# A fused decoder block on one core: small loads split by what waits for them, mix constants moved, call order relaid

## The chip, the cores and the metric

The kernel runs on one core of a Trainium2 chip. The time is device microseconds of one execution, from start to end on that core; the median of several executions stands for the kernel. One further execution was taken with the hardware profiler. All profile rows below come from that one, and "us" in them counts from the start of its span.

## The reference, cut to what matters

Sixteen sequences of 128 tokens with 256 channels go through three layers:

```python
# 1. attention (an RWKV block from an empty state), then its channel mix
h  = layer_norm(layer_norm(x)) * g + b;  hh = time_shift(h)          # hh[t] = h[t-1]
k, v, r = [(h * m + hh * (1 - m)) @ W.T for m, W in ((tm_mk, Wk), (tm_mv, Wv), (tm_mr, Wr))]
x1 = layer_norm(x) + sigmoid(r) * wkv(k, v, tm_first) @ Wo.T
h  = layer_norm(x1) * g2 + b2;  hh = time_shift(h)
kk = (h * cm_mk + hh * (1 - cm_mk)) @ Wkey.T                         # 256 -> 1024
x2 = x + x1 + sigmoid((h * cm_mr + hh * (1 - cm_mr)) @ Wcr.T) * (silu(kk) @ Wval.T)
# 2. cross attention: a WKV recurrence over 128 steps, keys from layer_norm(x2), values ctx
x3 = x2 + wkv_scan(w, u, layer_norm(x2), ctx)
# 3. mixture of experts on layer_norm(x3): 2 shared experts and the best 2 of 8
xf = layer_norm(x3);  score = sigmoid(xf @ w_router.T);  top2 = best two of score
out = x3 + shared(xf) + sum(weight * expert_e(xf) for e in top2)     # each: silu(g) * u, then down
```

The excerpt is a paraphrase: the reference spells out the helper functions, and the residual sums are written here as the kernel forms them. All inputs are float32.

## The kernel before

**Tiling.** The tokens are cut into eight items of two sequences (256 tokens). Every item goes through four families of calls, named by their first letter: `t_` (attention), `c_` (channel mix), `d_` (cross attention and the norm ahead of the experts) and `e_` (the two shared experts, in five steps of gate, up and down). `p_` prepares expert weights: each expert comes in four pieces of 480 KB (`raw`), which ACT rounds to float16 (`p_hi`) and VectorE subtracts from the original (`p_lo`), so that a pair of float16 matrices stands for the float32 one. Experts 0 and 1 of that numbering are the shared ones and stay on chip (`Ws`); the other eight go out to DRAM as pairs (`store_pair`) and come back whole (`load_weights`). `r_` routes: after every second item the scores of four token tiles are ranked, slots are counted with a matmul (`r_prefix`), and GpSimd scatters the rows to their experts (`r_scatter`, eight indirect DMAs). When all rows are scattered, 39 blocks of 128 rows run through the routed experts in a loop of their own (the routed half); what lies ahead of it is called the mixed half here.

**Order.** Each engine has one list of calls, written out by hand or by a planner, and runs it strictly in order; a call such as `t_k(3)` waits on semaphores for its inputs and then issues. SP's list holds the loads and stores, so a load whose buffer isn't free stops all loads behind it in the list. The lists of SP, GpSimd, ACT, VectorE and TensorE stand in the code one after another. In TensorE's list the float32 projections `t_k`, `t_v`, `t_r`, `t_o`, `c_kk(0..3)`, `c_cr`, `c_kv0`, `c_kv1` are eight matmuls each ("a float32 group"), and `e_g`, `e_u`, `e_down` twelve float16 matmuls each ("a shared group"). `t_turn`, `c_turn`, `d_turn`, `d_yT` and `d_xfT` are groups of four transposes.

**What ties calls together.** Turned attention input and attention output share one PSUM bank (`pF`), so `t_turn(i)` waits for `t_x1(i-1)`. The normalised x of an item (`t_xn`) is overwritten by the next, so it also waits for `t_x1(i-1)`. Four more PSUM banks rotate (`ring`); the table `BANK` gives each call its bank, and `take_bank` makes it wait until the bank's previous content is read. Only two buffers hold raw pieces: piece 3 is loaded to where piece 1 was, once `p_lo(1)` is done.

**The start.** SP's list begins with the first x, the channel-mix weights, ctx, the attention weights, the residual, the rest of the channel-mix weights, two expert pieces, and then `load_consts`. That call issues two small loads, the vectors (`vec`, 12 KB: gains, shifts, mix shares, w and u) and the router weights (`rw`, 8 KB), and both count up the semaphore `consts`. VectorE, after ten small memsets, waits for 32 there (L691), makes the mix constants (L693 to L698: one subtraction and eight products) and the row of w (L700), and only then begins its list with `t_stats(0)` (L704, L708). GpSimd turns the variance into a reciprocal square root, ACT normalises (L461, L474), TensorE transposes (L1066), and ACT writes the two parts of each mix (`t_parts`, L454 and L455), the first readers of the mix constants. ACT, too, waits for 32 on `consts` at its head. The router weights are read by `d_lg`, TensorE's logits matmul (L1148).

Of the kernel before, what the change touches and what calls it, by code (L numbers as in the profile page):

```python
# [15 lines left out]
ALU = mybir.AluOpType  # L16
# [56 lines left out]
def build(nc, x, ctx, vecs, attn_w, expert_w, router_w, out):  # L73
    with ExitStack() as held:
# [154 lines left out]
        def _(sp):  # L229
# [76 lines left out]
            zero_rows(6)(1); zero_rows(0)(1); load_residual_x(1); zero_rows(2)(1); zero_rows(5)(1); zero_rows(7)(1)  # L306
            zero_rows(3)(1); zero_rows(1)(1); zero_rows(4)(1); load_x_item(2); load_raw(0)(1); zero_rows(6)(2); load_raw(1)(1)
            zero_rows(0)(2); zero_rows(2)(2); zero_rows(5)(2); zero_rows(7)(2); zero_rows(3)(2); zero_rows(1)(2); zero_rows(4)(2)
            load_residual_x(2); load_x_item(3); zero_rows(6)(3); load_ctx(1); load_raw(2)(1); zero_rows(0)(3); zero_rows(2)(3)
            zero_rows(5)(3); zero_rows(7)(3); load_raw(3)(1); zero_rows(3)(3); zero_rows(1)(3); zero_rows(4)(3); load_x_item(4)  # L310
            load_raw(0)(2); load_residual_x(3); load_raw(1)(2); load_ctx(2); load_x_item(5); load_residual_x(4); load_raw(2)(2)
            store_pair(0)(2); load_raw(3)(2); store_pair(1)(2); load_raw(0)(3); store_pair(2)(2); load_raw(1)(3); store_pair(3)(2)
            load_ctx(3); load_x_item(6); store_base(0); load_raw(2)(3); store_pair(0)(3); load_raw(0)(4); store_pair(2)(3)
            load_raw(3)(3); store_pair(1)(3); load_residual_x(5); load_raw(2)(4); store_pair(0)(4); load_raw(1)(4)
# [17 lines left out]
        def _(pool):  # L332
# [111 lines left out]
        def _(act):  # L444
            act_fn = nc.scalar.activation
            act.wait_ge(S["consts"], 32)
# [185 lines left out]
            t_xn(0); t_hn(0); t_parts("k")(0); t_parts("v")(0); t_parts("r")(0); t_q(0); t_e(0); t_tanh(0); p_hi(0)(0); p_hi(1)(0)  # L632
            c_hn(0); c_parts("k")(0); c_parts("r")(0); c_silu(0)(0); c_silu(1)(0); c_tanh(0); c_silu(2)(0); c_silu(3)(0); t_xn(1)
            p_hi(2)(0); t_hn(1); p_hi(3)(0); t_parts("k")(1); t_parts("r")(1); t_parts("v")(1); d_hn(0); t_q(1); t_tanh(1); t_e(1)
            d_kT(0); d_relu2(0); d_relu1(0); d_exp2(0); d_exp1(0); t_xn(2); p_hi(0)(1); t_hn(2); c_hn(1); t_parts("k")(2)
            c_parts("k")(1); t_parts("r")(2); p_hi(1)(1); t_q(2); t_parts("v")(2); t_e(2); t_tanh(2); c_silu(0)(1)
            c_parts("r")(1); d_xf(0); c_silu(1)(1); c_silu(2)(1); c_silu(3)(1); d_xT(0); t_xn(3); d_xhi(0); c_tanh(1); c_hn(2)
            t_hn(3); p_hi(2)(1); t_parts("r")(3); t_parts("k")(3); t_parts("v")(3); t_tanh(3); c_parts("r")(2); d_hn(1); t_q(3)
            c_parts("k")(2); d_kT(1); t_e(3); c_tanh(2); p_hi(3)(1); d_relu1(1); d_relu2(1); d_exp1(1); d_exp2(1); c_silu(0)(2)
            p_hi(0)(2); c_silu(1)(2); e_silu(0)(0); c_silu(2)(2); t_xn(4); c_silu(3)(2); t_hn(4); e_silu(1)(0); e_hi(0)(0)  # L640
            c_hn(3); e_hi(1)(0); p_hi(1)(2); t_parts("r")(4); t_parts("k")(4); t_parts("v")(4); t_tanh(4); c_parts("k")(3)
            d_xf(1); e_silu(2)(0); c_parts("r")(3); d_xhi(1); d_xT(1); d_hn(2); e_hi(2)(0); e_silu(3)(0); r_exp(0); d_kT(2)
            e_hi(3)(0); t_q(4); c_tanh(3); t_e(4); e_silu(4)(0); c_silu(0)(3); p_hi(3)(2); p_hi(2)(2); d_relu2(2); d_relu1(2)
# [408 lines left out]
        def _(pe):  # L1052
# [70 lines left out]
            def c_kv1(i):  # L1123
                project_back(pC, Wval, C["s"], FC, [1]).then_inc(S["c_kv"], 1)
# [232 lines left out]
```

## Time and profile before

| | us |
|---|---|
| median of 3 runs | 711.24 (709.25 to 712.35) |
| the profiled execution | 711.27 |
| its span, first to last instruction | 709.5 |
| TensorE busy (87% of the span) | 614.6 |
| VectorE busy | 436.6 |
| ScalarE (ACT) busy | 400.6 |
| GpSimd busy | 188.6 |

The profiled execution stands at the median of the runs. Busy shares are means over stages with different limits, so the table says little about what a change at one place is worth; the stages have to be read one by one. A busy TensorE is not a TensorE at its peak, as its matmuls overlap and its clock is granted at one of two levels.

### The profile page before, as it was taken

Reading aid. Unit: us, or ns where it says so; the run is one execution under the profiler, and the core shown is the slowest. Engines: PE = TensorE matmul, PEld = TensorE weight load, DVE = VectorE, ACT = ScalarE, POOL = GpSimd, SP = SyncE. Lnnn points to the kernel's source line nnn. Section 1 sums busy time; section 2 is a strip of 40 time slices with the busy share of each in tenths; the row PEclk is TensorE's granted clock in tenths of the full one; section 3 lists DMA queues with packets and bytes.
Section 4 is the critical chain, followed back from the end, with each engine's and each line's share of the span. In section 5 each row is a group of like instructions: output and inputs, shape, how many; then the busy total and the mean of one; then the engine's idle time right before and its main releaser. Section 6 shows DMA issues by size and latency. Waiting matters only on the chain.

```text
span 709.5 us, 13690 instructions
## 1 busy us (share of the span) xinstructions
PE 614.6 (87%) x4120; PEld 492.6 (69%) x4121; DVE 436.6 (62%) x860; ACT 400.6 (56%) x701; POOL 188.6 (27%) x293
## 2 busy tenths in 40 slices
PE   0458659899999999999998788969999999999991
PEld 0336448778888888888887577736777766677770
DVE  0243494687888986976978787724555545555550
ACT  0545688997879877879496556213333333333330
POOL 0221122145252142320124201401223233322322
PEclk9979659999999999999999999989999999999997
DMA  9585373014265323674926945821332222233221
GB/s 334 212 297 181 141 229 136 32 60 127 68 204 183 101 71 91 222 207 158 347 59 198 378 195 204 288 66 38 49 50 45 45 46 50 46 47 50 45 31 23
DMA packets 39391, 94.98 MB, mean 134 GB/s; under 512 B 4400, under 2 KB 22576, under 8 KB 38960
## 3 DMA queue, kind: packets, MB, share of 16 engines
q1 hardware_dynamic: 32192, 85.01, 35.7%
q0 software_dynamic: 7152, 9.34, 8.0%
q8 instruction: 30, 0.49, 0.3%
q14 instruction: 17, 0.14, 0.1%
HBM read 50.26 MB, written 44.07 MB: 133 GB/s over the span
## 4 chain that ended last, share of the span: by engine, by line
PE 77%; issue 5%; DMA 4%; DVE 4%; POOL 4%; ACT 3%; SPq 1%; POOLq 0%; ACTq 0%; DVEq 0%
PE psum L1072 14%; PE psum L1169 12%; PE psum L1079 10%; PE psum L1220 9%; PE psum L1222 9%; PE psum L1221 9%; PE psum L1203 6%; PE psum L1245 3%; POOL rows L417 2%; PE psum L1066 2%; DMA rw<-router_w 2%; DMA rows<-xf,r_ix 1%; PE psum L1215 1%; DMA out<-m_y,m_to 1%; PE psum L1148 1%
## 5 line engine op out<-in xcount | busy, mean ns | idle before, releaser
L1169 PE MATMUL psum<-xhi,Ws 128*128 128x256 f16 x640 | 114.1, 274 | 9.3 <-DVE g_h L945 6.0
L1169 PE MATMUL psum<-xlo,Ws 128*128 128x256 f16 x320 | 87.8, 274 | 0.0
L1220 PE MATMUL psum<-W,m_xhi 128*128 x234 | 81.4, 348 | 1.1 <-DVE m_xlo L965 1.1
L1221 PE MATMUL psum<-W,m_xhi 128*128 x234 | 81.4, 348 | 0.0
L1222 PE MATMUL psum<-W,m_xlo 128*128 x234 | 81.4, 348 | 0.0
L426 POOL DMA_INDIRECT out<-m_y,m_to x39 | 61.1, 1566 | 70.3 <-DVE m_y L988 68.7
L1169 PEld LDWEIGHTS psum<-xhi,Ws 128*128 128x128 f16 x640 | 63.2, 99 | 18.7 <-issue 10.8
L630 ACT ACTIVATE m_hhi<-psum 128x640 f16<-128x640 f32 x39 | 27.5, 705 | 69.2 <-PE psum L1245 69.2
L1072 PE MATMUL psum<-c_mk_,aw_c 128*128 128x256 f32 x256 | 63.9, 398 | 3.0 <-issue 2.8
L981 DVE TENSOR_TENSOR m_hlo<-psum,m_hhi 128x640 f16<-128x640 f32 x39 | 32.2, 825 | 47.8 <-ACT m_hhi L630 47.8
L417 POOL DMA_INDIRECT rows<-xf,r_ix x32 | 40.1, 1254 | 74.7 <-DVE xf L907 49.3
L1079 PE MATMUL psum<-aw_c,c_st_ 128*128 128x256 f32 x256 | 57.9, 380 | 0.7 <-ACT c_st_ L526 0.7
L1203 PE MATMUL psum<-Ws,g_hi 128*128 128x256 f16 x320 | 54.6, 273 | 3.7 <-DVE g_lo L953 3.7
L1072 PEld LDWEIGHTS psum<-c_mk_,aw_c 128*128 128x128 f32 x256 | 49.7, 201 | 10.6 <-issue 3.9
L1220 PE MATMUL psum<-W,m_hhi 128*128 x195 | 53.2, 273 | 1.7 <-DVE m_hlo L981 1.7
L1221 PE MATMUL psum<-W,m_hhi 128*128 x195 | 53.2, 273 | 0.0
L1222 PE MATMUL psum<-W,m_hlo 128*128 x195 | 53.2, 273 | 0.0
L1079 PEld LDWEIGHTS psum<-aw_c,c_st_ 128*128 128x128 f32 x256 | 47.8, 190 | 7.2 <-ACT c_st_ L526 1.1
L975 DVE TENSOR_TENSOR m_h<-m_sg,psum 128x512 f32<-128x512 f32 x39 | 26.8, 687 | 40.4 <-PE psum L1222 40.4
L1203 PE MATMUL psum<-Ws,g_lo 128*128 128x256 f16 x160 | 43.6, 273 | 0.0
L623 ACT ACTIVATE m_sg<-psum 128x128 f32<-128x128 f32 x39 | 10.8, 278 | 54.0 <-PE psum L1222 54.0
L1220 PEld LDWEIGHTS psum<-W,m_xhi 128*128 128x128 f16 x234 | 23.1, 99 | 21.8 <-issue 4.0
(219 smaller groups left out, 1385.1 us busy)
## 6 DMA issues: line engine op xcount, KB each, us to landing
raw<-expert_w SPq DMA_DIRECT2D x40, 480.0 KB, 4.3
rows<-zeros SPq DMA_DIRECT2D x32, 516.0 KB, 7.6
pairs<-pair SPq DMA_DIRECT2D x32, 480.0 KB, 5.3
W<-pairs SPq DMA_DIRECT2D x8, 1920.0 KB, 11.0
m_x<-rows SPq DMA_DIRECT2D x39, 129.0 KB, 2.1
xin<-x SPq DMA_DIRECT2D x8, 256.0 KB, 3.3
ctxin<-ctx SPq DMA_DIRECT2D x8, 256.0 KB, 5.5
xres<-x SPq DMA_DIRECT2D x8, 256.0 KB, 3.1
```

The costliest lines, as they stand in the source:

```text
L417: g.indirect_dma_start(out=rows, out_offset=bass.IndirectOffsetOnAxis(ap=R["ix"][q % 2][:, j, m:m + 1], axis=0), in_=xf[:, m, j, :], in_of ...
L426: g.indirect_dma_start(out=out, out_offset=bass.IndirectOffsetOnAxis(ap=M["to"][k][:], axis=0), in_=M["y"][k][:], in_offset=None, compute_ ...
L630: act_fn(M["hhi"][:], pH, ACT.Identity).then_inc(S["b_hhi"], 1)
L975: v.tensor_tensor(M["h"][:, 0:512], M["sg"][:, 0:512], pU, ALU.mult).then_inc(S["b_h"], 1)
L981: v.tensor_tensor(M["hlo"][:], pH, M["hhi"][:], ALU.subtract).then_inc(S["b_hlo"], 1)
L1072: last = pe.matmul(ps[:, m * TOK:(m + 1) * TOK], w[:, c, o * P:(o + 1) * P], src[:, c, :], start=(c == 0), stop=(c == HC - 1))
L1079: last = pe.matmul(ps[:, n * H:(n + 1) * H], src[:, c, n * P:(n + 1) * P], w[:, c, :], start=(c == 0), stop=(c == inputs - 1))
L1169: last = pe.matmul(ps[:, m * TOK:(m + 1) * TOK], Ws[:, s, part, at:at + P], rhs[:, c * TOK:(c + 1) * TOK], start=(c == 0 and part == 0 and ...
L1203: last = pe.matmul(pE[:, n * H:(n + 1) * H], h[u % 2][:, a], Ws[:, s, part, at:at + H], start=(p == 0 and m == 0 and n == 0 and h is G["hi ...
L1220: pe.matmul(ps, x_of(0, c), w_of(0, c), start=(c == 0), stop=False)
L1221: pe.matmul(ps, x_of(0, c), w_of(1, c), start=False, stop=False)
L1222: last = pe.matmul(ps, x_of(1, c), w_of(0, c), start=False, stop=(c == inputs - 1))
```

## The change

Five things are edited.

1. `load_consts` issues the vectors alone, and the waits on `consts` ask for 16 instead of 32. The router weights get a call `load_router` and a semaphore `router_in`; `d_lg` waits for it.
2. SP's list begins with `load_consts`. One expert piece, the first x, the router weights and the attention weights follow, then piece 3 and the second x.
3. The mix constants and the row of w become a call, `mix_constants`, which stands in VectorE's list behind `t_stats(0)`.
4. All five lists are laid out anew. TensorE runs the same 260 calls in another order; in the head, `t_turn(1)` to `t_r(1)` now come ahead of `c_turn(0)`. ACT's list holds the same 324 calls and begins with `p_hi(1)(0)`; VectorE's holds one call more.
5. `BANK`, the table of rotating PSUM banks, has other numbers.

No operation of the computation is added or removed.

```diff
-            def load_consts():
-                sp.dma_start(vec[:], vecs).then_inc(S["consts"], 16)
-                sp.dma_start(rw[:], router_w).then_inc(S["consts"], 16)
+            def load_consts():
+                sp.dma_start(vec[:], vecs).then_inc(S["consts"], 16)
+            def load_router():
+                sp.dma_start(rw[:], router_w).then_inc(S["router_in"], 16)
...
-            load_x_item(0); load_attention(1); load_ctx(0); load_attention(0); load_residual_x(0); load_attention(2)
-            load_raw(0)(0); load_raw(1)(0); load_consts(); zero_rows(6)(0); zero_rows(0)(0); zero_rows(2)(0); zero_rows(5)(0)
-            zero_rows(7)(0); zero_rows(3)(0); zero_rows(1)(0); zero_rows(4)(0); load_x_item(1); load_raw(2)(0); load_raw(3)(0)
+            load_consts(); load_raw(1)(0); load_x_item(0); load_router(); load_attention(0); load_raw(3)(0); load_x_item(1)
+            load_ctx(0); load_raw(0)(0); load_attention(1); load_attention(2); load_residual_x(0); zero_rows(1)(0)
+            zero_rows(6)(0); zero_rows(7)(0); zero_rows(5)(0); zero_rows(3)(0); zero_rows(2)(0); zero_rows(0)(0); zero_rows(4)(0)
...
 # ScalarE
-            act.wait_ge(S["consts"], 32)
+            act.wait_ge(S["consts"], 16)
...
-            t_xn(0); t_hn(0); t_parts("k")(0); t_parts("v")(0); t_parts("r")(0); t_q(0); t_e(0); t_tanh(0); p_hi(0)(0); p_hi(1)(0)
-            c_hn(0); c_parts("k")(0); c_parts("r")(0); c_silu(0)(0); c_silu(1)(0); c_tanh(0); c_silu(2)(0); c_silu(3)(0); t_xn(1)
+            p_hi(1)(0); t_xn(0); t_hn(0); t_parts("k")(0); t_parts("v")(0); t_parts("r")(0); t_q(0); p_hi(0)(0); t_e(0); t_tanh(0)
+            p_hi(3)(0); t_xn(1); t_hn(1); t_parts("k")(1); t_parts("v")(1); t_parts("r")(1); t_q(1); c_hn(0); t_e(1); t_tanh(1)
+            c_parts("k")(0); c_parts("r")(0); p_hi(1)(1); c_silu(0)(0); p_hi(2)(0); c_hn(1); c_silu(1)(0); c_silu(2)(0); c_tanh(0)
...
 # VectorE (the body of mix_constants is the old lines, indented)
-            dve.wait_ge(S["consts"], 32)
+            def mix_constants():
+                dve.wait_ge(S["consts"], 16)
...
-            t_stats(0); t_mix("k")(0); t_mix("v")(0); t_mix("r")(0); t_a(0); t_wkv(0); t_g(0); p_lo(0)(0); p_lo(1)(0); t_x1(0)
-            c_stats(0); c_xs(0); c_mix("k")(0); c_mix("r")(0); t_stats(1); p_lo(2)(0); p_lo(3)(0); c_z(0); c_x2(0); d_stats(0)
+            t_stats(0); mix_constants(); p_lo(1)(0); t_mix("k")(0); t_stats(1); t_mix("v")(0); t_mix("r")(0); p_lo(0)(0); t_a(0)
+            t_wkv(0); t_g(0); p_lo(3)(0); t_x1(0); c_xs(0); c_stats(0); t_mix("k")(1); t_mix("v")(1); t_mix("r")(1); t_a(1)
...
 # TensorE
             def d_lg(i):
                 pe.wait_ge(S["d_xT"], i + 1)
+                pe.wait_ge(S["router_in"], 16)
...
-            t_turn(0); t_k(0); t_v(0); t_r(0); t_o(0); c_turn(0); c_kk(0)(0); c_kk(1)(0); c_cr(0); c_kk(2)(0); c_kk(3)(0)
-            c_kv0(0); c_kv1(0); t_turn(1); t_k(1); t_r(1); t_v(1); d_turn(0); t_o(1); t_turn(2); c_turn(1); t_k(2); t_r(2)
-            d_yT(0); c_kk(0)(1); t_v(2); c_kk(1)(1); c_kk(2)(1); t_o(2); c_kk(3)(1); d_xfT(0); c_cr(1); d_lg(0); c_kv0(1)
-            t_turn(3); c_kv1(1); t_r(3); c_turn(2); t_k(3); t_v(3); c_cr(2); d_turn(1); c_kk(0)(2); c_kk(1)(2); c_kk(2)(2)
-            c_kk(3)(2); t_o(3); e_g(0)(0); e_u(0)(0); e_g(1)(0); e_u(1)(0); c_kv0(2); t_turn(4); c_kv1(2); d_yT(1); e_down(0)(0)
+            t_turn(0); t_k(0); t_v(0); t_r(0); t_o(0); t_turn(1); t_k(1); t_v(1); t_r(1); c_turn(0); t_o(1); c_kk(0)(0)
+            c_kk(1)(0); c_kk(2)(0); c_cr(0); c_kk(3)(0); c_kv0(0); t_turn(2); c_kv1(0); t_k(2); c_turn(1); t_r(2); t_v(2)
+            c_kk(0)(1); d_turn(0); c_kk(1)(1); c_kk(2)(1); c_cr(1); c_kk(3)(1); t_o(2); c_kv0(1); t_turn(3); c_kv1(1); d_yT(0)
+            t_k(3); c_turn(2); t_r(3); t_v(3); d_xfT(0); c_kk(0)(2); d_turn(1); d_lg(0); c_kk(1)(2); c_cr(2); c_kk(2)(2)
+            e_g(0)(0); t_o(3); c_kk(3)(2); e_g(1)(0); e_u(0)(0); c_kv0(2); t_turn(4); c_kv1(2); e_u(1)(0); t_k(4); d_yT(1); t_r(4)
...
-            e_down(4)(4); c_kk(3)(7); e_g(0)(5); e_g(1)(5); r_prefix(2); e_g(2)(5); e_g(3)(5); e_g(4)(5); c_kv0(7); c_cr(7)
-            c_kv1(7); d_yT(6); e_u(0)(5); e_u(1)(5); d_xfT(6); e_u(2)(5); d_turn(7); d_lg(6); e_down(0)(5); e_u(3)(5); e_g(0)(6)
+            e_down(1)(4); e_g(4)(4); e_u(4)(4); e_g(0)(5); d_turn(6); e_g(1)(5); c_kk(0)(7); e_down(2)(4); r_prefix(2); c_kk(1)(7)
+            c_kk(2)(7); e_down(3)(4); e_down(4)(4); c_kk(3)(7); c_cr(7); c_kv0(7); e_u(0)(5); c_kv1(7); d_yT(6); e_u(1)(5)
+            e_g(2)(5); e_u(2)(5); e_g(3)(5); e_u(3)(5); e_down(0)(5); d_xfT(6); e_g(4)(5); d_lg(6); d_turn(7); e_u(4)(5)
```

## Rows read from the trace of the kernel before

**Rows 1.** Busy time by stage: window, its length, busy us by engine, PEclk, DMA, GB/s.
```profile
5.00:17.00 12.00, 0.00 (x0) 0.00 (x0) 0.00 (x0) 0.00 (x0) 0.00 (x0) 1.00 1.01 386
...
24.00:102.00 78.00, 48.14 (x168) 37.47 (x166) 36.45 (x58) 47.62 (x86) 12.81 (x28) 0.77 0.56 202
69.50:73.20 3.70, 3.68 (x9) 2.98 (x10) 1.38 (x2) 3.70 (x9) 1.55 (x3) 0.50 1.04 414
...
146.00:365.00 219.00, 216.10 (x1504) 190.52 (x1505) 178.97 (x305) 178.49 (x304) 65.96 (x104) 0.99 0.46 147
365.00:403.00 38.00, 31.21 (x212) 26.22 (x212) 30.77 (x54) 24.72 (x36) 12.12 (x16) 0.96 0.72 241
403.00:446.00 43.00, 38.29 (x346) 33.67 (x347) 34.25 (x55) 26.96 (x40) 3.00 (x5) 1.00 0.61 238
...
466.00:709.50 243.50, 223.81 (x1560) 156.20 (x1560) 112.58 (x273) 76.56 (x156) 68.32 (x78) 0.97 0.27 44
```

**Rows 2.** The chain that ended last: start, us, what it was.
```profile
5.31 11.82 DMA rw<-router_w
...
465.91 2.16 DMA m_x<-rows
```

**Rows 3.** Timeline of the start: start, us, engine, line, output and inputs, [idle before].
```profile
0.78 0.39 SPq L241 DMA_DIRECT2D xin<-x  x1
...
17.15 0.17 DVE L693 TENSOR_SCALAR mixes<-vec 128x10 f32<-128x10 f32 x1 [15.00 <-DMA rw<-router_w]
...
18.36 0.74 DVE L704 BATCH_NORM_STATS2 t_st<-xin 128x6 f32<-128x256 f32 x2
...
21.05 1.09 ACT L461 ACTIVATE t_xnt<-xin,t_rr 128x256 f32<-128x256 f32 x2 [3.61 <-POOL t_rr L377]
...
23.65 1.09 PE L1066 MATMUL psum<-ident_sb,t_hnt 128*128 128x128 f32 x4 [23.65 <-POOL r_minus_spare L349]
...
36.39 2.23 DVE L722 TENSOR_TENSOR Ws<-raw,Ws 128x960 f16<-128x960 f32 x2
...
38.53 0.68 DVE L757 SCALAR_TENSOR_TENSOR x<-psum,t_xnt 128x512 f32<-128x512 f32 x1
```

**Rows 4.** DMA issues of the first 12 us: KB each, us from issue to landing.
```profile
xin<-x SPq DMA_DIRECT2D x1, 256.0 KB, 3.3
```

**Rows 5.** Timeline from the first channel mix to the first shared-expert matmul, TensorE.
```profile
43.41 1.12 PE L1066 MATMUL psum<-ident_sb,c_hnt 128*128 128x128 f32 x4 [5.09 <-ACT c_hnt L461]
47.32 5.89 PE L1072 MATMUL psum<-c_mk_,aw_c 128*128 128x256 f32 x16 [2.80 <-issue]
...
66.09 0.60 PE L1066 MATMUL psum<-ident_sb,t_hnt 128*128 128x128 f32 x4
...
77.81 0.60 PE L1066 MATMUL psum<-ident_sb,d_hnt 128*128 128x128 f32 x4
...
104.47 0.60 PE L1136 MATMUL psum<-ident_sb,d_ndt 128*128 128x128 f32 x4
...
115.27 0.60 PE L1066 MATMUL psum<-ident_sb,xf 128*128 128x128 f32 x4
...
146.01 0.27 PE L1169 MATMUL psum<-xhi,Ws 128*128 128x256 f16 x1 [1.00 <-ACT c_st_ L526]
```

**Rows 6.** The chain again: one float32 group, one shared group at the full clock.
```profile
113.70 1.73 PE psum L1072 x8
...
165.82 1.31 PE psum L1169 x12
```

**Rows 7.** Timeline, TensorE: the third count's last matmuls and item 6's xf turn.
```profile
375.06 1.04 PE L1160 MATMUL psum<-r_sel,r_ones 128*128 128x8 f32 x8
...
399.83 0.69 PE L1066 MATMUL psum<-ident_sb,xf 128*128 128x128 f32 x4 [0.20 <-ACT xf L461]
```

**Rows 8.** Timeline, ACT: a table load and the ACTIVATE behind it.
```profile
76.90 1.28 ACT L499 ACT_TABLE_LOAD   x1
...
78.20 0.63 ACT L499 ACTIVATE t_ei<-t_et 128x512 f32<-128x512 f32 x1
```

More of the change, by code:

```diff
@@ L307, in _ @@
[L307 to L314, printed above, removed]
@@ L325, in _ @@
+            store_base(5); load_raw(2)(9); store_pair(0)(9); load_raw(3)(9); store_pair(1)(9); load_weights(5); load_weights(6)
+            store_pair(2)(9); store_pair(3)(9); load_weights(7); store_base(6); first_x(); store_base(7)
             with sp.Fori(1, BLOCKS // 2) as pair_of_blocks:
@@ L690, in _ @@
             v.memset(D["w_row"][:, :, 0:1], NEG).then_inc(S["zero_cols"], 1)
[L691 to L700 removed]
+            def mix_constants():
+                dve.wait_ge(S["consts"], 16)
+                share = vec[:, VECS.index("tm_mk"):VECS.index("cm_mr") + 1, :]
+                v.tensor_scalar(mixes[:, 0], share, -1.0, 1.0, ALU.mult, ALU.add).then_inc(S["mixes"], 1)
+                dve.wait_ge(S["mixes"], 1)
+                for ln, a, b in (("ln1", 0, 3), ("ln2", 3, 5)):
+                    gain, shift = [vec[:, VECS.index(ln + end):VECS.index(ln + end) + 1, :].to_broadcast([P, b - a, HC]) for end in ("_g", "_b")]
+                    for at, of, by in ((1, share[:, a:b], gain), (2, share[:, a:b], shift), (3, mixes[:, 0, a:b], gain), (4, mixes[:, 0, a:b], shift)):
+                        v.tensor_tensor(mixes[:, at, a:b], of, by, ALU.mult).then_inc(S["mixes"], 1)
+                for c in range(HC):
+                    v.tensor_copy(D["w_row"][:, c * NS:(c + 1) * NS, 1:], V["w"][c].unsqueeze(1).to_broadcast([P, NS, T])).then_inc(S["w_row"], 1)
             def stats(src, st, mv, s_st, s_mv, i):
@@ L1025, in _ @@
+            e_h(4)(7); e_lo(3)(7); e_lo(4)(7); e_base(7)
             x_low(0, 0)
@@ L1278, in _ @@
-            c_kk(3)(2); t_o(3); e_g(0)(0); e_u(0)(0); e_g(1)(0); e_u(1)(0); c_kv0(2); t_turn(4); c_kv1(2); d_yT(1); e_down(0)(0)
-            t_r(4); c_turn(3); e_down(1)(0); t_k(4); e_g(2)(0); t_v(4); d_xfT(1); e_g(3)(0); e_u(2)(0); d_lg(1); d_turn(2)
-            e_u(3)(0); c_cr(3); e_down(2)(0); e_g(4)(0); c_kk(0)(3); r_prefix(0); e_u(4)(0); e_g(0)(1); c_kk(1)(3); e_down(3)(0)
-            e_g(1)(1); c_kk(2)(3); t_o(4); e_g(2)(1); e_down(4)(0); e_g(3)(1); c_kk(3)(3); t_turn(5); e_g(4)(1); c_kv0(3)
@@ L1282, in _ @@
-            e_u(0)(1); c_kv1(3); d_yT(2); t_r(5); c_turn(4); e_u(1)(1); e_u(2)(1); e_u(3)(1); t_k(5); d_xfT(2); t_v(5); e_u(4)(1)
-            e_down(0)(1); d_turn(3); d_lg(2); c_kk(0)(4); e_down(1)(1); c_kk(1)(4); e_down(2)(1); c_kk(2)(4); t_o(5); c_kk(3)(4)
-            e_down(3)(1); c_cr(4); e_down(4)(1); t_turn(6); e_g(0)(2); e_u(0)(2); e_g(1)(2); e_u(1)(2); t_k(6); c_kv0(4); d_yT(3)
-            t_r(6); t_v(6); c_kv1(4); t_o(6); d_xfT(3); e_down(0)(2); d_lg(3); e_down(1)(2); c_turn(5); e_g(2)(2); t_turn(7)
@@ L1286, in _ @@
-            e_g(3)(2); e_u(2)(2); d_turn(4); e_u(3)(2); r_prefix(1); c_kk(0)(5); e_g(4)(2); c_kk(1)(5); e_u(4)(2); e_down(2)(2)
-            c_kk(2)(5); e_g(0)(3); e_down(3)(2); e_u(0)(3); e_g(1)(3); c_kk(3)(5); e_u(1)(3); e_g(2)(3); t_k(7); e_down(4)(2)
-            e_g(3)(3); e_u(2)(3); c_kv0(5); d_yT(4); e_u(3)(3); e_down(0)(3); c_cr(5); c_kv1(5); t_r(7); d_xfT(4); c_turn(6)
-            t_v(7); e_down(1)(3); e_g(4)(3); e_down(2)(3); e_u(4)(3); e_down(3)(3); d_turn(5); d_lg(4); c_kk(0)(6); c_cr(6)
@@ new lines, in _ @@
+            e_g(2)(0); t_v(4); e_g(3)(0); e_u(2)(0); e_g(4)(0); d_xfT(1); c_turn(3); e_down(0)(0); d_lg(1); t_o(4); e_u(3)(0)
+            e_down(1)(0); e_u(4)(0); c_kk(0)(3); d_turn(2); c_kk(1)(3); e_down(2)(0); e_down(3)(0); r_prefix(0); c_kk(2)(3)
+            c_cr(3); c_kk(3)(3); e_down(4)(0); t_turn(5); e_g(0)(1); e_g(1)(1); e_u(0)(1); c_kv0(3); t_k(5); e_u(1)(1); c_kv1(3)
+            e_g(2)(1); d_yT(2); e_g(3)(1); t_v(5); e_g(4)(1); c_turn(4); e_u(2)(1); e_down(0)(1); e_u(3)(1); d_xfT(2)
@@ new lines, in _ @@
+            e_down(1)(1); e_u(4)(1); t_r(5); d_turn(3); d_lg(2); e_g(0)(2); c_kk(0)(4); e_g(1)(2); t_o(5); e_g(2)(2); e_down(2)(1)
+            c_kk(1)(4); e_down(3)(1); c_kk(2)(4); e_down(4)(1); c_cr(4); c_kk(3)(4); t_turn(6); e_u(0)(2); c_kv0(4); d_yT(3)
+            t_k(6); e_u(1)(2); c_kv1(4); e_u(2)(2); t_r(6); d_xfT(3); t_v(6); c_turn(5); e_g(3)(2); d_lg(3); e_u(3)(2); e_g(4)(2)
+            d_turn(4); e_down(0)(2); e_down(1)(2); r_prefix(1); t_o(6); c_kk(0)(5); e_u(4)(2); c_kk(1)(5); e_down(2)(2)
@@ new lines, in _ @@
+            c_kk(2)(5); c_cr(5); e_down(3)(2); c_kk(3)(5); e_down(4)(2); e_g(0)(3); e_g(1)(3); c_kv0(5); t_turn(7); e_g(2)(3)
+            e_u(0)(3); e_g(3)(3); e_u(1)(3); d_yT(4); e_g(4)(3); c_kv1(5); t_r(7); e_u(2)(3); t_k(7); d_xfT(4); e_u(3)(3); t_v(7)
+            d_lg(4); e_down(0)(3); e_u(4)(3); c_turn(6); d_turn(5); e_down(1)(3); t_o(7); e_down(2)(3); c_kk(0)(6); e_g(0)(4)
+            c_kk(1)(6); e_down(3)(3); c_kk(2)(6); e_down(4)(3); c_kk(3)(6); c_cr(6); e_g(1)(4); e_u(0)(4); c_kv0(6); e_u(1)(4)
@@ L1300, in _ @@
+            e_u(2)(6); e_down(4)(5); e_u(3)(6); e_u(4)(6); d_yT(7); e_down(0)(6); e_down(1)(6); e_down(2)(6); d_xfT(7); d_lg(7)
+            e_g(0)(7); e_down(3)(6); e_g(1)(7); e_u(0)(7); e_g(2)(7); r_prefix(3); e_g(3)(7); e_u(1)(7); e_g(4)(7); e_u(2)(7)
+            e_down(4)(6); e_u(3)(7); e_down(0)(7); e_u(4)(7); e_down(1)(7); e_down(2)(7); e_down(3)(7); e_down(4)(7)
             pe.wait_ge(S["r_route"], 1)
```

201 lines of the change are left out of this document (95 added, 106 removed).

## The prediction

> **What bounds the kernel now.** I read the busy time by stage first, then the chain of waits, then the timelines of the stages that stand out. There are two halves. From 466 us on the routed blocks run, 243.5 us that no edit touches [rows 1]. Ahead of that lies the mixed half (attention, channel mix, cross attention, shared experts, routing), and there TensorE is the bound only in the middle: from 146 to 365 it is busy 216.1 of 219.0 us. From 24 to 102 it is busy 48.1 of 78.0 us at a granted clock of 0.77, from 365 to 403 it loses 6.8 us, from 403 to 446 another 4.7 [rows 1].
>
> The chain holds two single waits to see. One is the load of the router weights, issued at 5.31 and landed 11.82 us later; the other is the first block's rows at 465.91, after the last scatter [rows 2]. The router load holds up work that doesn't need it: one semaphore counts both small loads, VectorE makes the mix constants behind it (15.00 us of its idle time end there), and the first statistics stand behind those constants at 18.36 [rows 3], though their input had landed at 0.8 + 3.3 = 4.1 us [rows 3, 4]. TensorE's first turn comes at 23.65 [rows 3].
>
> **The start.** The vectors are now issued first, then one expert piece (480 KB), then x, then the router weights on a semaphore of their own, which only d_lg waits for, much later. So the first statistics wait for x alone. x has 492 KB ahead of it; from 5 to 17 us the queue moved 386 GB/s [rows 1], so these take 1.3 us and x lands at 0.8 + 3.3 + 1.3 = 5.4. The bounds are 4.1 (as before) and 6.7 (the pieces ahead cost double). I take 5.6, for the later issue: 18.36 - 5.6 = 12.8 us earlier (11.7 to 14.3).
>
> The mix constants move behind the first statistics: their 1.2 us (17.15 to 18.36) now lie beside GpSimd's square root, the normalising and the turn, 5.3 us from statistics to turn [rows 3]. They cost nothing; without that cover 1.2 us. The vectors' own price is not in the trace: they were issued just ahead of the router weights, behind 5 MB, and what stood there landed within 11.8 us [rows 2]. So it lies between nothing and 11.8 us, in which case the constants would be ready at 0.8 + 11.8 + 1.2 = 13.8, against a first reader at about 12 (the new first turn and its 1.1 us). I take nothing, as that queue was full.
>
> SP now stops at expert piece 3 until VectorE has finished piece 1, and then at the second x until the first is normalised. Queued behind are ctx, piece 0, the channel-mix weights, the residual and the zero rows. Piece 1 is done 1.2 (constants) + 1.1 us (half of 2.23 for two [rows 3]) after the statistics, about 9 us. The 480 + 256 + 256 + 480 + 1,280 KB up to the channel-mix weights need 7.3 us at 386 GB/s: landed by 19, wanted after 40. Hidden; if not, every microsecond of lateness there is one lost.
>
> **The order in the head.** Now items 0 and 1 both go through attention before the channel mix of item 0. Walked by the old durations:
> - First turn 5.6 + 5.3 = 10.9. Attention of item 0 took from 23.65 to 38.53 + 0.68, 15.6 us; an expert piece now stands ahead of its exponentials, +1.1 [rows 3]. It ends at 27.6.
> - Both items share a PSUM bank and the normalised x, so item 1 starts normalising only then: 2.6 us to its turn (21.05 to 23.65 [rows 3]), 30.2. From turn to last projection item 1 took 66.09 to 77.8, 11.7 us [rows 5]: 41.9. Behind it comes item 0's channel-mix turn, and 3.9 us on (43.41 to 47.32) its first projection: 45.8, against 47.32. From there it took 18.8 us to the next turn [rows 5]; that turn now stands one group (1.73 [rows 6]) earlier, and a piece (1.1) is in the way: 64.0.
> - From that turn to the first d_turn it was 11.7 us: 75.7 (was 77.81). From there the recurrence's turn came 26.7 us later, and xf's turn 10.8 after that [rows 5]. These are waits on ACT and VectorE, so I keep them: 113.2.
> - Between that turn and the first shared-expert matmul the old order has twelve projections and some turns, 23.1 us by the unit prices [rows 6], and took 30.7 us [rows 5]. The new order has four, 8.2 us in all: 10.9 at the same pace. First shared-expert matmul: 124.1 instead of 146.01.
>
> So 21.9 us earlier, of which 12.8 are the start and 9.1 the order. Not all is kept: counted down the lists at 1.73 us a float32 group [rows 6], two groups less (3.5 us) of TensorE's calls now stand ahead of that matmul, and they come later, where TensorE is full. Order net -5.6 us; the bounds are -16 (the recurrence's chain shortens, as its engines have less beside it) and +8 (the clock, below).
>
> **The end of the mixed half.** Turning item 6's xf needs the third scatter landed. From the count's matmul to that turn it was 375.06 to 399.83, 24.8 us [rows 7]; at 1.73 us a float32 group and 1.31 us a shared one [rows 6] the old order put 12.2 us of calls between them, the new one 22.7. TensorE's loss there, 6.8 us, would shrink by 10.5 of the 12.6 uncovered, to give 5.7; the last item's routing behind it keeps its own loss of 4.7, so I take 4 (0 to 6.8). From item 7's logits to 465.91 both lists have nearly the same calls: nothing.
>
> **Table loads.** ACT's list alternates between two function sets; counted down the lists, the new one alternates 32 times against 28. Four more loads of 1.28 [rows 8] are 5.1 us. ACT is busy 178.5 of 219 us in the full stage [rows 1], so most hides; I take a quarter, 1.3 (0 to 5.1). After the load at 76.90 the next ACTIVATE starts at 78.20, with no further wait [rows 8]. The Trainium skill (ScalarE: Activation LUTs, What ACT_TABLE_LOAD costs) counts a drain besides, 2.66 us a switch: a quarter of four would be 2.7, and the sum 1.4 higher. The row shows no drain, and decides.
>
> Other edits (PSUM bank numbers, zero rows and GpSimd's calls in another order) move no more bytes and run no more operations: nothing, and their ends are in the last rival.
>
> **Sum.** -12.8 - 5.6 - 4.0 + 1.3 = -21.1. The profiled execution took 711.27 us for a span of 709.5; the median of the runs is 711.24, the same. Forecast: 690.2 us.
>
> **Rivals.**
> *The order buys only a cold clock (696 to 703).* Attention of item 1 hangs serially on item 0, so TensorE waits in short stretches all through the head. The stage from 24 to 102 was granted 0.77, and from 69.50 to 73.20, at 0.50 (1.2 GHz), TensorE got through one group of eight in 3.70 us [rows 1], against 1.73 at full clock [rows 6]. If the order is neutral, 711.3 - 12.8 - 4 + 1.3 = 695.8. If six to seven groups more fall to the lower level (2.0 us each, 13 us), it costs 13 - 5.6 = 7.4: 703.2. For it: that low clock in just this stretch. Against: the old order waited as long, the channel-mix projection alone 2.80 us [rows 5]. The Trainium skill (TensorE: Matmul & The Clock Gate, Part 1) makes half rate the default state, which activity releases; by that rule a head of short bursts is paid at the dear price. The trace agrees in that stretch.
> *The head shrinks further (678).* The recurrence of item 0 shared ACT and VectorE with item 1's attention. If its 37.5 us fall to 28 and the scatter's whole loss goes: 690.2 - 9.5 - 2.8 = 677.9.
> *The change doesn't do what it says: the vectors are slow (696).* At 11.8 us on their own the constants are 1.8 us late, SP's stop at piece 3 lasts 6 us longer and item 1's x comes that much later: 690.2 + 6.
> *The full stage clogs (722, slower).* Place: TensorE's queue between the first shared matmul and the last channel mix, where calls run strictly in list order on four rotating banks newly assigned. If calls stand ahead of inputs that aren't ready, the stage runs at the share of 365 to 446, (31.2 + 38.3)/81 = 86%, instead of 99%: 216.1/0.86 = 251, 32 us more [rows 1]. The sign turns from 216.1/(219 + 21.1) = 90% busy on. For it: VectorE has little to spare there (179 of 219). Against: the same calls at nearly the same spacing ran at 99% [rows 1].
>
> **Chances.** Forecast 0.42 (own range 684 to 695), neutral order or cold clock 0.25, further 0.22, slow vectors 0.04, clogged 0.07. A measurement tells 0.5%, 3.6 us, from no change: faster 0.91, within 0.03, slower 0.06. The range reaches over the two large rivals: 676 to 703.
>
> **What would show it.** The start is right if the first statistics stand near 5.6 and the first turn near 10.9, with no wait on the router load. The order is right if the first shared-expert matmul comes near 124; at 133 it bought nothing, at 114 the second rival holds. The end is right if under 3 us of waiting stand ahead of item 6's xf turn. ACT must show four more table loads. I am wrong if TensorE is busy below 95% from that matmul to the last channel mix, or if the routed half lasts other than 243.5 us.

## The result, and the profile after

The changed kernel takes 675.05 us (median of 4 runs, 673.50 to 676.17) against 711.30 (4 runs beside it): ratio 0.9501, 95% interval 0.9475 to 0.9527. That is 36.2 us faster. The forecast was 21.1 us faster, and the time lies 1 us below the low end of its range. The profiled execution has a span of 671.7 us against 709.5 [rows 1], so it gained 37.8 us, and this is what the marks below divide up.

The start, in the timeline of after (start, duration, engine, line, operation, [idle time before <- what ended it]):

```profile
0.78 0.39 SPq L236 DMA_DIRECT2D vec<-vecs  x1
1.23 0.42 SPq L256 DMA_DIRECT2D raw<-expert_w  x1
1.70 0.42 SPq L243 DMA_DIRECT2D xin<-x  x1
2.16 0.43 SPq L239 DMA_DIRECT2D rw<-router_w  x1
5.67 0.75 DVE L707 BATCH_NORM_STATS2 t_st<-xin 128x6 f32<-128x256 f32 x2 [3.52 <-DMA xin<-x]
6.62 0.14 DVE L696 TENSOR_SCALAR mixes<-vec 128x10 f32<-128x10 f32 x1
11.64 1.08 PE L1069 MATMUL psum<-ident_sb,t_hnt 128*128 128x128 f32 x4 [11.64 <-POOL r_minus_spare L351]
```

The first statistics wait for x alone and stand at 5.67, where they were at 18.36 [rows 3]; the first turn moved from 23.65 to 11.64. (The releaser named there, a constant of GpSimd's, is an inferred one; the normalised x is what the turn reads.) The router load is gone from the chain of waits; its first long piece is now the load of x:

```profile
1.70 3.95 DMA xin<-x
```

The same calls of the head, cut into stages between the same marks: first turn, channel mix, third turn, recurrence, first shared-expert matmul. Before, by stage (stretch, length, busy time and instructions of PE, PEld, DVE, ACT, POOL, granted clock, DMA share, GB/s):

```profile
23.60:47.30 23.70, 11.45 (x40) 8.68 (x41) 9.25 (x15) 13.89 (x28) 1.89 (x7) 0.88 0.49 178
47.30:66.00 18.70, 17.99 (x72) 15.19 (x73) 3.92 (x7) 8.85 (x15) 2.50 (x8) 0.88 0.55 197
66.00:77.80 11.80, 8.97 (x30) 7.14 (x29) 4.34 (x9) 8.89 (x18) 2.09 (x4) 0.71 0.95 371
77.80:115.30 37.50, 23.32 (x90) 18.19 (x89) 28.74 (x48) 27.18 (x49) 9.14 (x20) 0.73 0.48 162
115.30:146.00 30.70, 27.83 (x137) 23.48 (x136) 16.98 (x32) 27.54 (x49) 9.54 (x20) 1.00 0.16 49
```

After, with the later stages that answer to the 146:365, 365:403 and 466:709.5 of [rows 1]:

```profile
11.60:30.00 18.40, 11.14 (x36) 8.50 (x36) 9.67 (x18) 11.93 (x23) 3.81 (x13) 1.00 0.97 365
30.00:44.40 14.40, 10.56 (x40) 8.46 (x41) 4.85 (x7) 11.79 (x26) 0.94 (x3) 0.76 1.03 408
44.40:57.50 13.10, 12.41 (x57) 10.57 (x57) 5.46 (x12) 9.78 (x17) 4.95 (x12) 1.00 0.98 353
57.50:69.40 11.90, 11.68 (x57) 9.84 (x56) 6.07 (x12) 10.41 (x22) 1.95 (x4) 1.00 0.82 320
69.40:101.50 32.10, 24.27 (x113) 19.30 (x111) 27.40 (x44) 28.08 (x47) 10.05 (x19) 1.00 0.41 138
101.50:115.75 14.25, 10.85 (x48) 8.90 (x49) 8.91 (x17) 12.77 (x21) 4.24 (x10) 0.88 0.54 165
115.75:322.70 206.95, 206.62 (x1433) 181.71 (x1432) 172.88 (x292) 176.29 (x294) 60.92 (x98) 1.00 0.43 138
336.00:366.00 30.00, 27.95 (x190) 24.28 (x190) 26.07 (x40) 19.40 (x29) 14.87 (x16) 1.00 0.74 247
428.60:671.70 243.10, 224.82 (x1579) 157.41 (x1577) 113.92 (x275) 76.38 (x156) 68.34 (x78) 0.97 0.27 44
```

Two columns are to be read together: PE's busy time against the length (what is missing is waiting), and the clock. Before, the two stages from 66 to 115.3 ran at 0.71 and 0.73, so a good part of TensorE's time there went at the lower of its two levels, 1.2 GHz; after, the stages from 44.4 to 101.5 run at 1.00. The clock column doesn't show all of it: the stage 11.60:30.00 has 1.00, and yet its first projection took 3.75 us, against 1.89 for its third:

```profile
15.56 3.75 PE L1075 MATMUL psum<-t_mk_,aw_t 128*128 128x256 f32 x8 [2.84 <-DVE t_mk_ L715]
```

From first turn to first shared-expert matmul TensorE waited 32.8 us before (122.4 less 89.6 busy) and 23.2 after (104.1 less 80.9).

Counted against TensorE's calls at their unit prices [rows 6], so that a call moved across a mark doesn't count as a gain, the 37.8 us are: 12.0 at the first turn, 14.8 from there to the first shared-expert matmul (115.75, was 146.01 [rows 5]), 4.3 in the full stage up to item 7's channel-mix turn, 5.7 from there to item 6's xf turn (365.69, was 399.83 [rows 7]), 0.5 to the first load of the routed half (428.61, was 465.91 [rows 2]), 0.5 behind it.

### The profile page after: what moved, and what is told of

Same layout as the page of the kernel before. It is cut to its first block, busy times and chain, and to the rows that moved or that the text cites. A ratio compares the mean times of both kernels' runs of the same rounds, so it can differ in the third digit from the quotient of the medians.

```text
span 671.7 us, 13693 instructions
## 1 busy us (share of the span) xinstructions
PE 608.4 (91%) x4120; PEld 487.7 (73%) x4121; DVE 437.8 (65%) x860; ACT 405.7 (60%) x705; POOL 188.4 (28%) x293
## 4 chain that ended last, share of the span: by engine, by line
PE 79%; DVE 5%; DMA 4%; issue 4%; ACT 3%; POOL 3%; POOLq 0%; SPq 0%; DVEq 0%; ACTq 0%
PE psum L1173 14%; PE psum L1075 13%; PE psum L1082 11%; PE psum L1224 9%; PE psum L1226 9%; PE psum L1225 9%; PE psum L1207 5%; PE psum L1249 3%; PE psum L1069 2%; DMA out<-m_y,m_to 2%; PE psum L1219 1%; PE psum L1152 1%; POOL rows L419 1%; DVE d_ndt L839 1%; DMA pairs<-pair 1%
## 5 line engine op out<-in xcount | busy, mean ns | idle before, releaser
L1075 PE MATMUL psum<-c_mk_,aw_c 128*128 128x256 f32 x256 | 61.4, 386 | 2.3 <-ACT c_st_ L528 2.3
L1207 PE MATMUL psum<-Ws,g_hi 128*128 128x256 f16 x320 | 57.1, 281 | 0.6 <-DVE g_lo L956 0.6
L1075 PEld LDWEIGHTS psum<-c_mk_,aw_c 128*128 128x128 f32 x256 | 47.4, 192 | 9.1 <-issue 3.2
L1207 PE MATMUL psum<-Ws,g_lo 128*128 128x256 f16 x160 | 45.0, 281 | 0.0
L625 ACT ACTIVATE m_sg<-psum 128x128 f32<-128x128 f32 x39 | 10.8, 277 | 53.7 <-PE psum L1226 53.7
L598 ACT ACTIVATE g_hi<-g_h 128x512 f16<-128x512 f32 x40 | 25.2, 632 | 29.2 <-DVE g_h L948 22.9
```

The lines of the kernel that those rows point to most:

```text
L1075: last = pe.matmul(ps[:, m * TOK:(m + 1) * TOK], w[:, c, o * P:(o + 1) * P], src[:, c, :], start=(c == 0), stop=(c == HC - 1))
L1207: last = pe.matmul(pE[:, n * H:(n + 1) * H], h[u % 2][:, a], Ws[:, s, part, at:at + H], start=(p == 0 and m == 0 and n == 0 and h is G["hi ...
```

## The experiments

All ratios are to the kernel before, from runs on the same chip; a difference between two of them is taken at 708.9 us, the median of before there (708.6 to 708.9). Times of single calls are read from the one profiled execution of each kernel; of the kernel before, the executions alone range from 706.7 to 713.2 us on one chip.

**1. The parts alone.** First the new start with the old lists; x stands right behind the vectors there.

```diff
-            load_x_item(0); load_attention(1); ...
-            load_raw(0)(0); load_raw(1)(0); load_consts(); zero_rows(6)(0); ...
+            load_consts(); load_x_item(0); load_attention(1); ...
+            load_raw(0)(0); load_raw(1)(0); load_router(); zero_rows(6)(0); ...
```

> The kernel before with the new start alone (vectors alone on their semaphore and first, router weights later, mix constants behind the first statistics; all order lists else as before). Theory S (the gains add: start 12, order in the head 15, full stage 4, scatter 6): first turn near 11.5, first shared-expert matmul near 134, item 6's xf turn still 24 to 25 us behind the count's matmul, time 698 to 701. Rival (the start carries most, for all that follows runs warmer once it begins earlier): first shared matmul near 125 or earlier, time 680 to 688.

Measured: 695.80 us, ratio 0.9811 (0.9773 to 0.9849), 13.4 us faster. In the profiled execution, the fastest of the four (693.12): first turn 10.09, first shared matmul 129.12, item 6's xf turn 24.7 us behind the count's matmul as before. The time is under the forecast's 698: the head gave 16.9 us instead of 13.6, as some of its calls met the higher clock (item 1's first two projections took 1.97 and 1.96 us, before 3.75 and 3.19 in the same order). From first turn to first shared matmul it took 119.0 us, before 122.4. The rival's 125 and 680 to 688 did not come.

Then the new lists with the old start:

> The kernel after with the old start (both small loads on one semaphore behind 5 MB, constants ahead of the first statistics), all new lists kept. Theory S: first turn near 23.5, first shared matmul near 128, time 686 to 689. Rival (the new lists are worth something only with the early start): time 696 or more.

Measured: 687.70 us, ratio 0.9674 (0.9627 to 0.9722), 23.1 us faster; first turn 25.14, first shared matmul 130.52, which is 105.4 us from the one to the other. 13.4 + 23.1 = 36.5 against 35.4 for both together: the parts add, and the order is the larger one. The prediction had it at 8.3 of 21.1 us.

**2. The exchange at the top of the head.** Attention of item 1 ahead of item 0's channel mix, undone on TensorE, ACT and VectorE (TensorE's list):

```diff
-            t_turn(0); ... t_o(0); t_turn(1); t_k(1); t_v(1); t_r(1); c_turn(0); t_o(1); c_kk(0)(0)
-            c_kk(1)(0); c_kk(2)(0); c_cr(0); c_kk(3)(0); c_kv0(0); t_turn(2); c_kv1(0); ...
+            t_turn(0); ... t_o(0); c_turn(0); c_kk(0)(0); c_kk(1)(0); c_kk(2)(0); c_cr(0)
+            c_kk(3)(0); c_kv0(0); c_kv1(0); t_turn(1); t_k(1); t_v(1); t_r(1); t_o(1); t_turn(2); ...
```

> The kernel after with one thing of the head undone: item 0's channel mix stands ahead of item 1's attention again, on TensorE, ACT and VectorE. If the gain in the head is that exchange (theory S): first shared matmul 125 to 130, granted clock ahead of it near 0.75 to 0.85, time 684 to 690. Rival (the gain comes from what stands behind, the fewer projections ahead of the first shared matmul): time 674 to 679.

Measured: 695.26 us, ratio 0.9806 (0.9767 to 0.9844), 21.6 us of the gain lost, more than theory S said. First shared matmul 137.27, 21.5 later, at a granted clock of 0.86 from the first turn on. The third item's turn now waits where it had not:

```profile
76.12 1.12 PE L1069 MATMUL psum<-ident_sb,t_hnt 128*128 128x128 f32 x4 [7.50 <-ACT t_hnt L476]
```

So the rival falls, but this kernel overstates the exchange: what stands behind it was laid out for the new head.

**3. What the clock cost the old order.** Dummy matmuls fill TensorE's waits in the head of the start-only kernel. The first try counted a dummy at half its length:

```diff
-            t_turn(0); t_k(0); t_v(0); t_r(0); t_o(0); c_turn(0); c_kk(0)(0); ...
+            fill(50); t_turn(0); fill(24); t_k(0); t_v(0); t_r(0); fill(12); t_o(0); fill(45); c_turn(0); fill(24); c_kk(0)(0); ...
```

> The start-only kernel (new start, old lists) with dummy matmuls (identity times identity, written into a free bank) put into TensorE's waits in the head: they compute nothing that is used and only keep the engine busy. If part of what the old lists lose in the head is the cold clock (theory S: 5 us of it), the granted clock ahead of the first shared matmul rises above 0.95, that matmul comes at 123 to 125 instead of 129.1, and the time falls by 4 to 6 us against the start-only kernel, to 689 to 692. Rival (the clock there is paid beside waits on ACT and VectorE, so it costs nothing): within 1 us of 129 and of 695.8.

Measured: 713.78 us, ratio 1.0067 (1.0043 to 1.0092). The batch of 50 is 100 instructions and 13.89 us long, and the turn behind it comes at 15.54 instead of 10.09:

```profile
1.82 13.89 PE L1068 MATMUL psum<-ident_sb 128*128 128x128 f32 x100 [1.82 <-POOL ident_sb L341]
```

It says nothing of the clock. The second try has 32, 11, 5, 20, 11, and later 11, 24, 14, 12, 5:

> The start-only kernel with dummy matmuls in TensorE's waits of the head, now counted by what one measured in the run before (0.23 us, two instructions each), so that each batch ends inside its wait. Theory S (part of what the old lists lose in the head is the cold clock, on the path): granted clock above 0.95 up to the first shared matmul, which comes at 123 to 126 instead of 129.1; time 689 to 693. Rival (the cold clock there lies beside waits that end at the same time anyway): first shared matmul within 1 us of 129, time 694 to 697.

Measured: 689.66 us, ratio 0.9728 (0.9701 to 0.9756), 5.9 us faster than the start-only kernel. Its stages, from the recurrence on:

```profile
60.70:98.40 37.70, 32.59 (x199) 29.07 (x198) 28.24 (x50) 30.16 (x56) 11.96 (x28) 1.00 0.49 167
98.40:124.00 25.60, 22.71 (x110) 18.83 (x109) 16.39 (x29) 22.61 (x39) 7.44 (x12) 1.00 0.15 50
```

The clock is 1.00 in every stage up to 124 and no group of eight float32 matmuls behind the first turn takes more than 1.99 us, and the first shared matmul comes at 123.62 instead of 129.12. The lower clock was on the path, and here is the size of it: from first turn to that matmul the old order takes 122.4 us as it was and 113.1 at full clock (123.62 - 10.51).

**4. The same for the new order**, which is also a try at a better kernel:

```diff
-            t_turn(0); t_k(0); t_v(0); t_r(0); t_o(0); t_turn(1); t_k(1); ...
+            fill(n0); t_turn(0); fill(n1); t_k(0); t_v(0); t_r(0); t_o(0); fill(n2); t_turn(1); fill(n3); t_k(1); ...
```

> The kernel after with the same dummy matmuls in its four waits in the head (ahead of the first turn, the first projections of items 0 and 1, and the turn of item 1). Theory S: two projections that ran at the lower clock (3.75 us each) come down to 1.9, first shared matmul 2 to 4 us ahead of 115.75, time 671 to 673. Rival: the dummies stand in the way of the turns, time 675 or more.

Measured: 676.93 us, ratio 0.9554 (0.9529 to 0.9579): the over-long batch of 50 again, first turn 14.52. The two projections did come down, from 3.75 to 1.89 us.

> The kernel after with the dummies of its head cut to the waits (34, 9, 11 and 9 instead of 50, 18, 18 and 18). Theory S: no turn is delayed any more, the two projections come down from 3.75 to about 2 us, first shared matmul 113 to 114.5, time 672 to 674. Rival: within 1 us of 675.

Measured: 671.80 us, ratio 0.9476 (0.9452 to 0.9500), 1.8 us faster than after, which the intervals don't separate. First turn 11.67, first shared matmul 113.38, the two projections at 1.97. From first turn to that matmul the new order takes 104.1 us as it was and 101.7 with these four waits filled. Up to item 0's channel mix it gained 3.4 us (29.4 against 32.8); behind, its last two stages still show 0.89 and 0.88, so this is no run at full clock.

> The last one with x also issued ahead of the first expert piece: first turn near 10.9, everything up to the first shared matmul 0.8 us earlier again, time 671 to 673. Rival: the 0.8 us are lost again before the first shared matmul, as in the run with x first alone; time 673 to 675.

Measured: 669.29 us, ratio 0.9444 (0.9417 to 0.9472), the fastest of all; its interval lies below that of the kernel after. Only part of that is the head: the profiled execution is 5.8 us shorter than that of after, of which 3.3 stand up to item 6's xf turn (362.39 against 365.69). The other 2.5 lie behind it, where no dummy stands, and I can't place them. First turn 11.36 (31 dummies, begun at the lower clock, ended at 11.5 and held it), first shared matmul 112.93. x first alone:

> The kernel after with x issued ahead of the first expert piece (vectors, x, piece, router weights). Theory S: x lands 1.0 us earlier, first statistics near 4.6, first turn near 10.6, time 674. Rival: something else stands ahead of the first turn (ACT's split of that piece, GpSimd's square root), first turn unchanged, time 675.

Measured: 673.48 us, ratio 0.9508 (0.9483 to 0.9533), no difference from after: first turn 10.87 as theory S had it, but the first shared matmul at 116.45, as more of its projections met the lower level (3.15 us instead of 2.79 at 18.34, 3.76 instead of 2.94 at 109.39). An earlier start alone is not kept.

**5. The cover ahead of item 6's xf turn.**

```diff
-            e_g(2)(5); e_u(2)(5); e_g(3)(5); e_u(3)(5); e_down(0)(5); d_xfT(6); e_g(4)(5); ...
+            e_g(2)(5); d_xfT(6); e_u(2)(5); e_g(3)(5); e_u(3)(5); e_down(0)(5); e_g(4)(5); ...
```

> The kernel after with item 6's xf turn placed 5.2 us of shared-expert calls earlier on TensorE. If the later place is what hides the wait there (theory S), some 3 to 5 us of waiting appear ahead of it and the time is 678 to 680. Rival (the wait went because the scatter now ends early, not because of the cover): no wait, time 675 as before.

Measured: 680.13 us, ratio 0.9598 (0.9570 to 0.9626), 6.9 us slower than after, as theory S said. The wait is there, and the calls behind it (364.3 to 374.0) ran at a clock of 0.82, where the stage before had 1.00:

```profile
364.33 0.66 PE L1069 MATMUL psum<-ident_sb,xf 128*128 128x128 f32 x4 [4.20 <-ACT xf L463]
```

So all of the 5.7 us of the division can hang on the place of that turn. But it isn't the scatter that ends last. In after, the scatter's last issue starts at 352.13, and xf starts as GpSimd's root for it is done:

```profile
352.13 0.96 POOL L419 DMA_INDIRECT rows<-xf,r_ix  x1 [0.30 <-issue]
361.93 0.72 POOL L368 TENSOR_TENSOR d_r<-d_r 128x2 f32<-128x2 f32 x1
362.68 2.08 ACT L463 ACTIVATE xf<-x,d_r 128x256 f32<-128x256 f32 x4
```

Before, ACT did wait for the scatter's DMA, but the root had been ready at 396.2, so the scatter itself held xf for 1.5 us:

```profile
395.63 0.58 POOL L366 TENSOR_TENSOR d_r<-d_r 128x2 f32<-128x2 f32 x1
397.70 2.08 ACT L461 ACTIVATE xf<-x,d_r 128x256 f32<-128x256 f32 x4 [3.07 <-DMA rows<-xf,r_ix]
```

**6. The edits costed at nothing.** The constants ahead of the statistics, `mix_constants(); t_stats(0)` for `t_stats(0); mix_constants()`:

> The kernel after with the mix constants ahead of the first statistics again. If they cost what they last there: first statistics near 6.9, first turn 1.2 later (12.8), time 676.2. Rival: the vectors land before x and the constants run in that gap, first turn within 0.3 of 11.64, time unchanged.

Measured: 675.08 us, ratio 0.9505 (0.9472 to 0.9538), first turn 11.68. The vectors are there long before x, and the constants fit in the gap:

```profile
2.49 0.17 DVE L696 TENSOR_SCALAR mixes<-vec 128x10 f32<-128x10 f32 x1 [0.33 <-DMA vec<-vecs]
5.57 0.75 DVE L707 BATCH_NORM_STATS2 t_st<-xin 128x6 f32<-128x256 f32 x2 [1.79 <-DMA xin<-x]
```

And the router weights counted on `consts` again (both waits 32), loaded at the new place:

> The kernel after with the router weights counted on the vectors' semaphore again, loaded at the new place (fourth). If the place of the load made the gain, not the second semaphore (theory S): the router weights land 3.7 us after their issue at 2.16, near 5.9, ahead of the mix constants at 6.6, so first turn and time stay within 1 us of 11.6 and 675. Rival (the separate semaphore is needed): first turn 2 us or more later.

Measured: 673.67 us, ratio 0.9503 (0.9479 to 0.9527), first turn 11.96. It is the place of the load that counts: one semaphore would have done.

## Why the prediction was wrong, step by step

**Start, 12.8 forecast, 12.0 measured: right.** Statistics at 5.67 (5.6 forecast), turn at 11.64 instead of 10.9: from statistics to turn it took 6.0 us, not 5.3. Constants, vectors and semaphore cost nothing, as costed (vectors landed 1.8 us after issue; the slow-vectors rival is out). The 1.2 us that the constants were to cost without their cover did not come either (experiment 6).

**Order in the head, 5.6 forecast, 14.8 measured: this is the step that failed.** In the prediction's gross count it is 9.1 against 18.3 (146.01 - 115.75 - 12.0). Leg by leg, forecast and measured: first turn to item 0's channel mix 34.9 and 32.8, to the third turn 18.2 and 13.1, to `d_turn` 11.7 and 11.9, to the recurrence's turn 26.7 and 24.5, to xf's turn 10.8 and 7.6, to the first shared matmul 10.9 and 14.2. By experiments 3 and 4 and the rows below, the missing 9.2 are about half the clock and half the list:

- *The clock, an estimated 4 to 5 us.* The old order paid 122.4 - 113.1 = 9.3 us for the lower level; 3.3 of these went with the earlier start alone, in the same old order (119.0, experiment 1). For the new order the plain difference, 104.1 - 101.7 = 2.4, is too little, as its filled run fell to the lower level again further on. In after itself the filling is worth 3.4 us up to the channel mix, and the last leg has two projections that took 1.8 us too long together, against 1.89 for the one behind them:

```profile
108.80 2.94 PE L1075 MATMUL psum<-c_mk_,aw_c 128*128 128x256 f32 x8
111.53 2.66 PE L1082 MATMUL psum<-aw_c,c_mr_ 128*128 128x256 f32 x8
```

  That makes about 5.2, and 9.3 - 5.2 = 4.1. TensorE's busy time between the two marks gives a little more: it fell by 8.7 us (89.6 to 80.9), of which the two groups that now come later are 3.5, so the same calls took 5.2 us less.

  The walk took old durations over: "From there it took 18.8 us to the next turn" is a stretch granted 0.88, and the new one came to 13.1: 2.3 us of that is the clock (the first two projections took 5.89, the next two 3.62), 3.5 are the last back-projection, now behind the turn. It is two groups and not the one I counted: `c_kv0` and `c_kv1` are sixteen matmuls each, not eight as said ahead of the prediction. The prediction saw the clock only as a danger, as the rival in which the new order falls to it; it had 0.77 in [rows 1] and 3.70 us for what costs 1.73 at full clock, and read them as the rule of the stage instead of a price that the old order paid. The Trainium skill (TensorE: Matmul & The Clock Gate, Part 1) has half rate as the default which activity releases; the old order with filled waits agrees, 1.00 in every stage from the first turn to the first shared matmul.
- *The list, the other 4 to 5 us.* The largest part of it is in the recurrence, 3.2. "These are waits on ACT and VectorE, so I keep them" was false for one of the two legs, the 10.8 us from the recurrence's turn at 104.47 to xf's at 115.27 [rows 5]. Between them, before:

```profile
104.90 1.89 PE L1072 MATMUL psum<-c_mk_,aw_c 128*128 128x256 f32 x8
106.63 1.89 PE L1072 MATMUL psum<-t_mv_,aw_t 128*128 128x256 f32 x8
108.36 3.62 PE L1072 MATMUL psum<-c_mk_,aw_c 128*128 128x256 f32 x16
111.81 1.89 PE L1079 MATMUL psum<-aw_t,t_g 128*128 128x256 f32 x8
113.54 1.89 PE L1072 MATMUL psum<-c_mk_,aw_c 128*128 128x256 f32 x8
```

  No wait stands in it. Six float32 groups at 1.73, from 104.90 to 115.27, are the whole leg, and xf was ready at 110.27 + 2.08 = 112.35. The run at full clock repeats it to the hundredth:

```profile
82.08 0.60 PE L1143 MATMUL psum<-ident_sb,d_ndt 128*128 128x128 f32 x4
92.88 0.60 PE L1073 MATMUL psum<-ident_sb,xf 128*128 128x128 f32 x4
```

  The new list has three groups and a turn there, and the leg takes 7.6 us, now ended by ACT:

```profile
93.94 0.66 PE L1139 MATMUL psum<-ident_sb,d_ndt 128*128 128x128 f32 x4 [2.41 <-DVE d_ndt L843]
101.55 0.66 PE L1069 MATMUL psum<-ident_sb,xf 128*128 128x128 f32 x4 [0.15 <-ACT xf L463]
```

  The other leg, 26.7 before, took 24.5; in the old order at full clock it took 25.1 (57.02 to 82.08), so most of that is the clock. The last leg went the other way, 14.2 against 10.9. It was taken at the pace of an old leg priced at twelve groups, 23.1 us, which has fourteen, 26.6; and of its 14.25 us TensorE waits 3.4.

**End of the mixed half, 4.0 forecast, 5.7 measured: size right, cause half wrong.** The longer cover was the reason, as experiment 5 shows, but what it covers is the way from the recurrence's turn through statistics and root to xf. TensorE waits about 2 us from 336 to 366, where 6.8 were lost [rows 1], and none of it stands ahead of the xf turn (1.95 us are one wait on ACT, at 345.27). The counts of calls ahead of that turn, 12.2 and 22.7, are both 3.5 too low, as `c_kv0` and `c_kv1` are two groups each; their difference holds.

**Table loads, +1.3 forecast, nothing seen where it was put.** There are 32 of them as counted, at 1.28 us each. In the full stage, where the cost was put, all lie beside TensorE's work. Outside it one stands ahead of TensorE's first call (2.30), and two lie in a wait of TensorE's on ACT (81.98 and 343.24). On the chain that ended last stand four of the old loads (76.90, 136.21, 143.97, 270.04) and two of the new (75.11, 203.50). No run changes the loads alone, so their price by themselves stays open.

The full stage gained 4.3 us instead. Of these 2.6 are waiting that went: 2.9 us in the stretch of before that answers to 115.75:322.70 above, against 0.3. The other 1.7 are the clock once more: the old stage waits 1.4 us at 270.7, for ACT's work behind the load at 270.04; the stretch from 270 to 280 is granted 0.86 and 0.79, and a projection there took 3.46 us instead of 1.89; the new one has 1.00 throughout.

```profile
146.00:353.40 207.40, 204.50 (x1413) 180.07 (x1414) 170.68 (x287) 168.69 (x285) 61.35 (x95) 0.99 0.48 153
274.04 3.46 PE L1072 MATMUL psum<-c_mk_,aw_c 128*128 128x256 f32 x8
```

**The rivals.** The full stage did not clog (busy 99.8% up to item 7's channel-mix turn, 99.0% up to the last channel mix). "The head shrinks further", 677.9, came nearest, but that is luck: it had the recurrence fall from 37.5 to 28, as ACT and VectorE have less beside it; the stage fell to 32.1, by TensorE's own groups and the clock. The neutral order at 133 did not come. The range went wrong on one side: a price for the lower clock was given to the new order alone, none taken from the old.

## What to carry to other kernels

A duration taken from the old trace carries the clock it was run at and the queue it stood in: before moving it, ask whether the stretch had the full clock, and whether a wait or the engine's own calls filled it. Where an engine waits in many short stretches, an order that closes them gains twice, in the waits and in the clock of the calls between them: here an estimated 4 to 5 of the head's 18.3 us came by the clock. They can also be filled with unused matmuls, if each batch is timed first and ends inside its wait.

## What was not expected of the hardware

An idle TensorE has a price after the wait, too: the dummies do no work that is used and still took 5.9 us off the start-only kernel. Off the new one they took 4.0 us together with x first, which the head explains only in part. And an earlier start can be given back by the clock: with x first alone the first turn came 0.77 us earlier and the first shared matmul 0.70 us later.
